# Two graphs per core through four graph layers: another fixed order of the steps, and other rules for filler matmuls

### What does this kernel compute?

```python
# layer 0: transformer block, 8 heads of 16, attention masked by adj
scores = jnp.where(allowed[:, None], jnp.einsum('bhqd,bhkd->bhqk', q * scale, k), -jnp.inf)
ctx = jnp.einsum('bhqk,bhkd->bhqd', jax.nn.softmax(scores, axis=-1), v)
x = _layernorm(x + ctx @ Wo.T + bo, ln1_g, ln1_b)
x = _layernorm(x + jax.nn.relu(x @ W1.T + b1) @ W2.T + b2, ln2_g, ln2_b)
# layer 1: relations 1..4, masks by value of adj
h = jnp.einsum('rbnm,bmd->rbnd', masks, x)
y = jnp.einsum('rbnd,rdo->bno', h, weight) + bias
# layer 2: one head of graph attention
e = leaky_relu(s1[:, :, None] + s2[:, None, :], 0.2)
y = softmax(where(adj > 0, e, NEG_INF)) @ Wh
# layer 3: the same with 4 heads of 32
logits = leaky_relu(l_src[:, :, None, :] + l_dst[:, None, :, :], 0.2)
out = einsum('bijh,bjhc->bihc', softmax(where(adj == 1, logits, NEG_INF)), h)
# around every layer: x = layernorm(x + layer(x, ...))
```

### What was edited?

The order is no longer made when the program is built. Two tables hold, for every step in the order of `all_needs()`, its planned start in hundredths of a microsecond (`STARTS`) and its engine (`ENGINES`); `in_order()` sorts by start. The release times, the tie rules and `URGENCY` go. The planned durations in `COSTS` are other ones for many steps. The load of the transposed adjacency of graph 0 now formally needs two steps of graph 1. Filler matmuls now go into planned gaps over 0.35 us, for 0.8 of the gap; that the buffer is free is asked as before. The operations themselves stay the same.

```diff
@@ -62,38 +62,33 @@
 
 TENSOR, SCALAR, VECTOR, GPSIMD = "tensor", "scalar", "vector", "gpsimd"
 COSTS = {
-    "score": {TENSOR: 0.22}, "turn": {TENSOR: 0.48}, "sum": {TENSOR: 1.02}, "ctx": {TENSOR: 0.62}, "ctxT": {TENSOR: 0.32},
-    "wo": {TENSOR: 0.55}, "x1T": {TENSOR: 0.27}, "up": {TENSOR: 0.87}, "down": {TENSOR: 0.88}, "rel": {TENSOR: 0.44},
-    "relout": {TENSOR: 0.88}, "y1T": {TENSOR: 0.26}, "targets": {TENSOR: 0.48}, "targets3": {TENSOR: 0.48}, "wh": {TENSOR: 0.52},
-    "sum2": {TENSOR: 1.0}, "y2T": {TENSOR: 0.25}, "h3": {TENSOR: 0.55}, "sum3": {TENSOR: 1.02},
+    "score": {TENSOR: 0.22}, "turn": {TENSOR: 0.48}, "sum": {TENSOR: 1.02}, "ctx": {TENSOR: 0.45}, "ctxT": {TENSOR: 0.4},
+    "wo": {TENSOR: 0.45}, "x1T": {TENSOR: 0.27}, "up": {TENSOR: 0.87}, "down": {TENSOR: 0.88}, "rel": {TENSOR: 0.44},
+    "relout": {TENSOR: 0.88}, "y1T": {TENSOR: 0.26}, "targets": {TENSOR: 0.45}, "targets3": {TENSOR: 0.45}, "wh": {TENSOR: 0.46},
+    "sum2": {TENSOR: 0.95}, "y2T": {TENSOR: 0.25}, "h3": {TENSOR: 0.55}, "sum3": {TENSOR: 1.02},
     "pv3T": {TENSOR: 0.12},
-    "exp": {SCALAR: 0.65}, "evac": {SCALAR: 0.49, VECTOR: 0.61}, "sums_out": {SCALAR: 0.33}, "ctxT_out": {SCALAR: 0.33},
-    "x1T_out": {SCALAR: 0.33}, "up_out": {SCALAR: 0.78, VECTOR: 0.79}, "split_hi": {SCALAR: 0.33},
-    "split_mid": {SCALAR: 0.36},
-    "rel_out": {SCALAR: 0.52, VECTOR: 0.62}, "y1T_out": {SCALAR: 0.33}, "wh_out": {SCALAR: 0.55, VECTOR: 0.5}, "y2T_out": {SCALAR: 0.33},
-    "targets_out": {SCALAR: 0.52}, "prelu": {SCALAR: 0.62}, "pv3": {SCALAR: 0.17},
+    "exp": {SCALAR: 0.62}, "evac": {SCALAR: 0.49, VECTOR: 0.61}, "sums_out": {SCALAR: 0.28}, "ctxT_out": {SCALAR: 0.28},
+    "x1T_out": {SCALAR: 0.28}, "up_out": {SCALAR: 0.8, VECTOR: 0.79}, "split_hi": {SCALAR: 0.31},
+    "split_mid": {SCALAR: 0.3},
+    "rel_out": {SCALAR: 0.52, VECTOR: 0.62}, "y1T_out": {SCALAR: 0.28}, "wh_out": {SCALAR: 0.55, VECTOR: 0.5}, "y2T_out": {SCALAR: 0.33},
+    "targets_out": {SCALAR: 0.52}, "prelu": {SCALAR: 0.63}, "pv3": {SCALAR: 0.22},
     "qk_hi": {SCALAR: 0.65}, "qk_mid": {SCALAR: 0.55}, "qk_rest": {VECTOR: 0.7}, "qk_lo": {VECTOR: 0.63},
-    "b3w": {VECTOR: 0.2}, "prep": {TENSOR: 0.8}, "prep_out": {VECTOR: 1.0}, "qk": {TENSOR: 0.95}, "select": {TENSOR: 0.66}, "sym": {TENSOR: 0.52}, "load_adjT": {GPSIMD: 0.9}, "augment": {GPSIMD: 0.4}, "adj_sum": {GPSIMD: 6.0},
+    "b3w": {VECTOR: 0.13}, "prep": {TENSOR: 0.57}, "prep_out": {VECTOR: 0.75}, "qk": {TENSOR: 1.0}, "select": {TENSOR: 0.66}, "sym": {TENSOR: 0.52}, "load_adjT": {GPSIMD: 0.8}, "augment": {GPSIMD: 0.35}, "adj_sum": {GPSIMD: 6.1},
     "select_out": {SCALAR: 0.52, VECTOR: 0.62}, "v": {TENSOR: 1.0},
     "v_out": {VECTOR: 0.6},
-    "mask": {VECTOR: 0.62}, "bias0": {VECTOR: 0.62}, "ctx_out": {VECTOR: 0.65},
-    "wo_out": {VECTOR: 0.45}, "stats": {VECTOR: 0.81}, "center": {VECTOR: 0.62}, "norm": {VECTOR: 0.55},
-    "down_out": {VECTOR: 0.45},
-    "split_rest": {VECTOR: 0.36}, "split_lo": {VECTOR: 0.36}, "rel_masks": {VECTOR: 0.6}, "relout_out": {VECTOR: 0.45},
-    "masks": {VECTOR: 1.4}, "h3_out": {VECTOR: 0.52},
-    "pv2": {VECTOR: 1.14}, "pv3_out": {VECTOR: 1.41}, "block_norm": {VECTOR: 0.27},
-    "rstd": {GPSIMD: 0.75}, "block_rstd": {GPSIMD: 0.65}, "residual0": {GPSIMD: 2.6},
+    "mask": {VECTOR: 0.61}, "bias0": {VECTOR: 0.62}, "ctx_out": {VECTOR: 0.65},
+    "wo_out": {VECTOR: 0.34}, "stats": {VECTOR: 0.71}, "center": {VECTOR: 0.54}, "norm": {VECTOR: 0.55},
+    "down_out": {VECTOR: 0.35},
+    "split_rest": {VECTOR: 0.42}, "split_lo": {VECTOR: 0.38}, "rel_masks": {VECTOR: 0.6}, "relout_out": {VECTOR: 0.34},
+    "masks": {VECTOR: 1.35}, "h3_out": {VECTOR: 0.52},
+    "pv2": {VECTOR: 1.03}, "pv3_out": {VECTOR: 1.3}, "block_norm": {VECTOR: 0.34},
+    "rstd": {GPSIMD: 0.73}, "block_rstd": {GPSIMD: 0.62}, "residual0": {GPSIMD: 2.85},
     "residual1": {GPSIMD: 0.7}, "residual2": {GPSIMD: 0.7}}
 HOP = 0.2
-RELEASE = {("qk", 0): 4.7, ("v", 0): 6.0, ("b3w", 0): 17.0, ("qk", 1): 15.0, ("v", 1): 15.0, ("adj_sum", 1): 41.0,
-           ("rel_masks", 0): 73.0, ("rel_masks", 1): 82.0, ("load_adjT", 0): 60.0, ("wo", 0): 30.0, ("residual1", 0): 66.0, ("down", 0): 68.0,
-           ("augment", 0): 70.0, ("residual0", 0): 30.0, ("residual0", 1): 34.0}
-TO_STACK = 17.0
-SYM_RELEASE = (9.5, 12.5, 15.0, 17.0)
 WARMING = 7
 HELD = 3
 PARTS = 3 * HALVES
-WARM_GAP, WARM_SHARE, WARM_COST = 0.8, 0.5, 0.215
+WARM_GAP, WARM_SHARE, WARM_COST = 0.35, 0.8, 0.215
 
 
@@ -122,7 +117,7 @@
 
         add("residual0", b, 0)
         if b == 0:
-            add("load_adjT", b, 0)
+            add("load_adjT", b, 0, ("qk_lo", 1, 1), ("adj_sum", 1, 0))
             biased = [add("bias0", b, c, add("sym", b, c)) for c in range(C)]
         else:
             biased = [add("bias0", b, 0, add("adj_sum", b, 0, ("residual0", 1, 0)))] * C
@@ -332,229 +327,106 @@
...
-def release(step):
-
-    stage, b, n = step
-    if stage == "sym":
-        return SYM_RELEASE[n]
-    if stage == "score" and b == 0 and n[2] >= G0:
-        return 23.2
-    return RELEASE.get((stage, b), 0.0)
...
-def plan():
...
+def in_order():
+
+    needs = list(all_needs())
+    start = {step: t / 100 for step, t in zip(needs, STARTS)}
+    name = {"t": TENSOR, "s": SCALAR, "v": VECTOR, "g": GPSIMD, "y": "sync"}
+    on = {step: name[e] for step, e in zip(needs, ENGINES)}
+    end = {step: start[step] + COSTS[step[0]][on[step]] for step in needs}
+    order, uses, turned, free_at = [], ([], []), [], 0.0
+    for step in sorted(needs, key=start.get):
...
-    while ready:
-        best = None
-        for step in ready:
-            stage, b, n = step
-            more = limits(step)
-            if more is None or any(s not in done for s in more):
-                continue
-            for engine, length in COSTS[step[0]].items():
-                start = max(free_at[engine], release(step))
-                for s in needs[step] + more:
-                    hop = TO_STACK if s == ("qk_lo", 1, 1) else HOP if engine_of[s] != engine else 0.05
-                    start = max(start, done[s] + hop)
-                if engine == VECTOR and step[0] == "evac":
-                    start += SPARED
-                name = name_of(stage, n)
-                urgency = way_from(step) + URGENCY.get(name, 0.0) + URGENCY.get(f"{name} {b}", 0.0)
-                urgency += HASTE if step[1] == 0 else 0.0
-                key = (round(start / SLACK), -urgency, start + length)
-                if best is None or key < best[0]:
-                    best = key, step, engine, start, length
-        _key, step, engine, start, length = best
-        stage, b, n = step
-        fill = int((start - free_at[TENSOR]) * WARM_SHARE / WARM_COST)
-        if engine == TENSOR and fill and 0 < free_at[TENSOR] < start - WARM_GAP and at.get("turn", 0) == 0:
-            order.append((free_at[TENSOR], TENSOR, "first_warm", 0, fill))
-        elif engine == TENSOR and fill and start - free_at[TENSOR] > WARM_GAP and at.get("turn", 0) >= 2:
-            k = at["turn"]
-            before = ("evac", tiles[k - 2][1], tiles[k - 2])
-            if before in done and done[before] + HOP < free_at[TENSOR]:
-                order.append((free_at[TENSOR], TENSOR, "warm", 0, (k, fill)))
...
-URGENCY = {
-    "adj_sum": 101, "adj_sum 0": -130.5, "adj_sum 1": 20, "augment": 8, "augment 0": 29.5, "augment 1": 37,
...
-SPARED = 0
-HASTE = 55
-SLACK = 0.042
-PLANNED, USES = plan()
+        if on[step] == TENSOR:
+            gap = start[step] - free_at
+            fill = int(gap * WARM_SHARE / WARM_COST)
+            if fill and gap > WARM_GAP and not turned and free_at > 0:
+                order.append((TENSOR, "first_warm", 0, fill))
+            elif fill and gap > WARM_GAP and len(turned) >= 2 and end["evac", turned[-2][1], turned[-2]] + HOP < free_at:
+                order.append((TENSOR, "warm", 0, (len(turned), fill)))
+            free_at = end[step]
+        for ring, opening in enumerate((opens, gat_opens)):
+            use = opening(stage, b, n)
+            if use:
+                uses[ring].append((b, use[0]))
+        if stage in ("turn", "back"):
+            turned.append(n)
+        order.append((on[step], *step))
+    return order, uses
+
+
+
+STARTS = [
+    4550, 4860, 1070, 1133, 1454, 1517, 2059, 2293, 3053, 3638, 500, 614, 698, 787, 868, 600, 714, 798, 887, 991,
+    961, 1041, 1124, 1204, 1225, 1305, 1291, 1371, 1388, 1468, 1572, 1706, 1686, 1787, 1800, 1888, 1768, 1888, 1964,
...
+    9293, 9575, 9633, 9337, 9531, 9667, 9711, 9755, 9799, 9857, 9843, 9887, 9931, 9975, 10019, 10063, 10121, 10107,
+    10243, 10342, 10381, 10457, 10628, 10331, 10419, 10518, 10557, 10633, 10721, 6518, 7287, 10860, 10905, 10977,
...
+    14043, 13888, 13932, 13976, 14068, 14112, 14156, 14232, 14248, 14336, 14443, 14482, 14558, 14769, 14472, 14560,
...
+    19227, 19307, 19423, 19476, 19499, 19634, 19711,
+]
+ENGINES = (
```

(92 more changed lines are left out.)

### Where does the old version spend its time?

The page is one execution under the profiler, slowest core; times in us unless marked ns, Lnnn a source line. Parts: engine busy times, 40 slices in busy tenths (PEclk is TensorE's granted clock), DMA queues, the critical chain, the costliest instruction groups (busy, mean ns, idle before and its releaser), DMA issues.

```text
span 209.4 us, 5347 instructions; the slowest of 8 cores (207.8 to 209.7 us)
## 1 busy us (share of the span) xinstructions
PE 187.2 (89%) x1808; PEld 135.3 (65%) x1808; DVE 171.1 (82%) x523; ACT 166.3 (79%) x346; POOL 49.3 (24%) x81
## 2 busy tenths in 40 slices
PE   6989999999999999999999989799999787767680
PEld 2436866678787878775488858364977575545450
DVE  6268999999998899994538798978786995899993
ACT  4658899989899898995315496279999998899970
POOL 8007001991121201223003306220031141010021
PEclk9999999999999999999999999999999999988998
DMA  3959999498994000000000000000000000000001
GB/s 101 147 179 128 136 202 263 91 87 169 112 203 71 2 3 2 3 5 0 0 3 0 0 0 5 0 0 5 0 3 14 13 16 0 0 14 3 2 16 38
DMA packets 8458, 10.64 MB, mean 51 GB/s; under 512 B 1296, under 2 KB 7184, under 8 KB 8432
## 3 DMA queue, kind: packets, MB, share of 16 engines
q1 hardware_dynamic: 5712, 7.02, 16.5%
q0 software_dynamic: 2432, 2.89, 10.0%
q10 hardware_dynamic: 288, 0.39, 0.6%
HBM read 10.30 MB, written 2.10 MB: 59 GB/s over the span
## 4 chain that ended last, share of the span: by engine, by line
PE 49%; DVE 18%; ACT 16%; issue 13%; DMA 2%; POOL 0%; POOLq 0%; DVEq 0%; ACTq 0%
PE tr_ps L974 13%; PE acc_ps L987 7%; ACT probs L1251 6%; PE work_ps L1101 5%; PE work_ps L1081 5%; DVE masked L1446 4%; PE scores_ps L1018 4%; ACT masked L1308 4%; PE work_ps L1070 3%; ACT probsT L1256 3%; DVE probsT L1452 2%; DMA xT_s<-xT_in 2%; PE gat_ps L1018 2%; PE work_ps L948 2%; PE work_ps L927 2%
## 5 line engine op out<-in xcount | busy, mean ns | idle before, releaser
L974 PE MATMUL tr_ps<-ident,probs 128*128 128x128 f32 x416 | 63.7, 279 | 8.6 <-ACT probs L1251 7.0
L974 PEld LDWEIGHTS tr_ps<-ident,probs 128*128 128x128 f32 x416 | 47.8, 142 | 24.2 <-ACT probs L1251 14.4
L1256 ACT ACTIVATE probsT<-tr_ps 128x512 f32<-128x512 f32 x74 | 42.6, 593 | 5.4 <-PE tr_ps L974 4.9
L1246 ACT ACTIVATE probs<-masked,negmax 128x512 f32<-128x512 f32 x64 | 44.7, 721 | 2.4 <-DVE negmax L1446 1.8
L1446 DVE CUSTOM_DVE_ANT_0 masked<-scores_ps,bias 128x512 f32<-128x512 f32 x51 | 34.5, 686 | 4.1 <-PE scores_ps L1018 2.5
L858 POOL TENSOR_TENSOR rstd<-mv,half_neg 128x2 f32<-128x2 f32 x16 | 12.7, 794 | 71.9 <-DVE mv L1480 71.8
L1251 ACT ACTIVATE probs<-masked 128x512 f32<-128x512 f32 x40 | 28.6, 717 | 0.2
L1101 PE MATMUL work_ps<-stack,y_parts 128*128 128x512 bf16 x96 | 23.8, 379 | 1.5 <-DVE y_parts L1568 0.5
L1308 ACT ACTIVATE masked<-masked,st 128x513 f32<-128x513 f32 x32 | 21.9, 719 | 0.7 <-DVE masked L1446 0.7
L1452 DVE COPY probsT<-tr_ps 128x512 f32<-128x512 f32 x30 | 20.4, 686 | 0.5 <-PE tr_ps L974 0.4
L865 POOL TENSOR_TENSOR rstd<-mv,half_neg 128x1 f32<-128x1 f32 x16 | 9.2, 574 | 46.7 <-DVE mv L1488 46.7
(11 more groups left out here) (223 smaller groups left out, 332.8 us busy)
## 6 DMA issues: line engine op xcount, KB each, us to landing
stack<-parts_d SPq DMA_DIRECT2D x42, 64.0 KB, 4.2
parts_d<-scratch SPq DMA_DIRECT2D x12, 128.0 KB, 4.1
adj_s<-adj_in POOLq DMA_DIRECT2D x2, 512.0 KB, 11.2
adjT_s<-adjT_in POOLq DMA_DIRECT2D x2, 512.0 KB, 11.5
rest_s<-rest_w_in SPq DMA_DIRECT2D x1, 901.0 KB, 7.7
more_s<-more_w_in SPq DMA_DIRECT2D x1, 578.0 KB, 12.0
x_s<-x_in SPq DMA_DIRECT2D x2, 256.0 KB, 15.1
out<-x_s SPq DMA_DIRECT2D x8, 64.0 KB, 1.6
```

The costliest lines, as they stand in the source:

```text
L974: ins = nc.tensor.transpose(tr[t % 2][:, c * P:(c + 1) * P], probs[:, t % DEEP, c * P:(c + 1) * P], ident[:])
L1246: nc.scalar.activation(probs[:, t % DEEP, :], masked[:, t % DEEP, 0:N], ACT.Exp, bias=negmax[:, t:t + 1], scale=-1.0).then_inc(exp_done, 1)
L1256: nc.scalar.activation(probsT[:, t % TURNED_DEEP], chunks(tr[t % 2]), ACT.Copy).then_inc(evac_act, 1)
```

### How long did it take before?

| | |
|---|---|
| time, median of 3 runs | 211.4 us (211.3 to 211.41) |
| span of the profiled execution (slowest core) | 209.7 us |
| spans of the 8 cores | 207.8 to 209.7 us |
| PE busy | 188.1 us (90%) |
| VectorE (DVE) busy | 171.1 us (82%) |
| ScalarE (ACT) busy | 166.5 us (79%) |
| chain that ended last, by engine | PE 42%, DVE 16%, ACT 16%, issue 13%, DMA 7%, SyncE's queue 4% |
| PE clock granted, mean of the core | 0.980 |

### What was expected?

No single engine was taken to bound the whole: TensorE nearly always busy until about 120 us, then chains of short steps between engines. 3.1 + 1.0 + 0.5 = 4.6 us, from 211.4 to 206.8 us, between 203.3 and 211.0.

### Faster or slower?

The kernel now needs 1.1% more time.

The kernel became slower by 1.1%: 213.84 us (median; 213.1 to 214.35) against 211.41 us of the kernel before in the same runs, a ratio of 1.0111 with a 95% interval of 1.0086 to 1.0136.

The account below looks back on a forecast made before the run.

Parts of the forecast that it names:

- the allowance for the plan's errors: Graph 1's layer 1: some 60% of the plan's 5.2 us counted, 3.1 us, as fixed 0.2 us between engines is short of many waits.
- its way to a slower result: Fillers ahead of real matmuls, new-order stalls: twelve delays of 0.2 us beside lost hand-overs, 213.5 us; chance of slower 0.15.
- The step on the order: Graph 1's layer 1 ends sooner by the new order, 3.1 us; new order of layers 2 and 3, another 0.5 us.
- the 0.5 us of the later layers: Layers 2 and 3: their new order should give back another 0.5 us.
- The step on the clock: TensorE near 188 us: half speed loses 1.95 us; more fillers in the pauses ahead give back about 1 us.

### Why was the prediction wrong?

The forecast was 206.8 us, 4.6 us faster, in a range of 203.3 to 211.0, and the kernel takes 213.84 us, 2.4 us slower than the 211.41 of the kernel before.

**The main cause is one pair of steps in GpSimd's order.** The new order puts the load of graph 0's transposed adjacency, which waits until graph 1's whole stack has landed, ahead of the rstd of graph 0's first layer norm. On core 6 GpSimd waited 11.53 us for the stack, to 58.8 us; the rstd, whose input was ready at 53.6 us, started at 59.6; VectorE waited 4.20 us for it, and PE 2.01 us for VectorE. With this pair exchanged and nothing else, the new order took 208.65 us, 3.0 us less than the 211.68 of the kernel before in the same runs; with the pair exchanged the other way, the old order took 217.57 us instead of 211.68. So the stall costs 5.2 us in the new order and 5.9 us in the old one (5.6 us in the new order with the filler rule of before: 213.95 against 208.38).

**The step that failed** is the allowance for the plan's errors. The forecast took 60% of the 5.2 us that the plan promised at layer 1 and treated what is missing as a lag spread over many small waits; its way to a slower result was twelve delays of 0.2 us by fillers and lost hand-overs. The real error is in one place: one planned start that the trace rules out, which cost 5.2 us. The sign was in the trace of before: there the load started at 59.3 us after 2.80 us of waiting for the stack, and the new table has it at 48.6, ahead of a step planned for 52.4. The load could not start before the stack had landed, and the rstd behind it on GpSimd could not either, though its input was there. The old plan was told to release this load at 60.0 us, a line that the diff takes away. Comparing that one table entry with the one timeline row would have shown the stall. The forecast's way to the other side named stalls of the new order, but as twelve small delays, and its 213.5 us lies near the measured 213.84 by luck: twelve times 0.2 us on 211.4 would make 213.8 already, and the loss was one long wait of 5.2 us against a gain of some 3 us.

The Trainium skill, Trainium Architecture — The Big Picture, section Inside one NeuronCore, says that each engine has its own instruction stream and that the engines synchronise only through semaphores. This case's trace agrees: while GpSimd waited 11.53 us in its stream for a DMA, PE and VectorE went on until they needed its result; the rstd behind the load, which does not need that DMA, started at 59.6 us with its input ready at 53.6.

**The step on the order was right in mechanism, and near in size partly by luck.** It credited the new order with 3.1 us at layer 1 and 0.5 us later, 3.6 us in all. Without the stall, with the filler rule of before, the new order took 208.38 us against 211.68, 3.3 us less. The neighbour sums of layer 1 of graph 1, whose end the table puts at about 142.0 us, end at 145.1 us on the slowest core of the run with the load behind the rstd (old order: 148.4), 3.4 us sooner. So the plan promised 6.4 us there, not the 5.2 us that the forecast took from an earliest end of 147.2, and 3.4 of them came, 53%; the 60% had no row behind it, and the two errors offset each other. Nothing of the 0.5 us of the later layers shows: that run was 3.0 us faster in all. In PE's timeline, first that run:

```profile
139.28 4.05 PE L973 MATMUL work_ps<-stack,y_parts 128*128 128x512 bf16 x18
143.60 1.46 PE L973 MATMUL work_ps<-stack,y_parts 128*128 128x512 bf16 x6
```

then the kernel before:

```profile
143.09 4.48 PE L1101 MATMUL work_ps<-stack,y_parts 128*128 128x512 bf16 x20
147.85 0.59 PE L1101 MATMUL work_ps<-stack,y_parts 128*128 128x512 bf16 x2
```

and the kernel after, where the stall has turned the lead into a lag of 2.3 us (150.78 against 148.44):

```profile
145.00 4.05 PE L973 MATMUL work_ps<-stack,y_parts 128*128 128x512 bf16 x18
149.32 1.46 PE L973 MATMUL work_ps<-stack,y_parts 128*128 128x512 bf16 x6
```

**The step on the clock failed in full.** It took 1 us for fillers that keep the clock up near 190 us. They are worth nothing in time: 211.34 against 211.37 us with the new filler rule on the old order (44 fillers instead of 18), and 208.65 against 208.38 in the new order without the stall (34 instead of 12). The chain of the run with the load behind the rstd still shows half speed (1.2 instead of 2.4 GHz) near 186 us, then full speed for the same amount of work:

```profile
185.54 1.87 PE gat_ps L859 x32
...
191.78 1.01 PE scores_ps L859 x32
```

The granted clock says the same: from 180 to 190 us it was below 0.91 on six of the eight cores of the kernel before and on six of the run with the load behind the rstd and its 34 fillers. Over all cores and executions the fillers did raise its mean in the old order, from 0.987 to 0.991, and the time stayed. The Trainium skill, TensorE: Matmul & The Clock Gate, section Wait — 56ns, not 53.3ns?, gives 1.2 GHz cold and 2.4 GHz warm for the PE clock; the 1.87 and 1.01 us above, a ratio of 1.85, agree with about that.

**Part of the stall's price goes with the clock; how much stays open.** With PE short of work around 58 to 61 us, core 6 was granted 0.66 from 60 to 70 us, where the kernel before had 1.00, and four transposes then took 1.09 us. Two cores of the same execution compare better. On core 7 VectorE waited 3.56 us for the rstd, the granted clock from 60 to 70 us stayed 1.00, and the span was 207.1 us; on core 3 it waited 3.51 us, the clock was 0.83, and the span was 209.2 us. VectorE's timeline and the window of all engines (the last three numbers are clock, DMA share and GB/s), core 7:

```profile
59.27 0.61 DVE L1388 SCALAR_TENSOR_TENSOR x<-x,rstd,more_s 128x128 f32<-128x128 f32 x2 [3.56 <-POOL rstd L730]
```

```profile
60.00:70.00 10.00, 9.41 (x94) 7.10 (x97) 9.72 (x29) 8.70 (x18) 1.72 (x2) 1.00 0.33 54
```

and core 3:

```profile
59.70 0.61 DVE L1388 SCALAR_TENSOR_TENSOR x<-x,rstd,more_s 128x128 f32<-128x128 f32 x2 [3.51 <-POOL rstd L730]
```

```profile
60.00:70.00 10.00, 9.21 (x57) 7.40 (x61) 8.30 (x27) 7.10 (x14) 0.00 (x0) 0.83 0.39 58
```

With about the same wait, over 0.4 us later, the core with the lower clock ended 2.1 us later. In the old order with the load ahead of the rstd the like pair differs by 1.3 us (2.73 us of waiting at 1.00, span 212.1 us; 3.37 us at 0.83, 213.4 us). No run held the clock up through the stall with all else equal, so a split of the 5.2 us into wait and clock is not shown. Also open is why core 1 had its stack sooner, at 54.2 us, while the other cores of that execution had it from 55.8 to 60.2 us. Its SyncE issued the 32 transfers from 35.9 to 51.3 us and they landed after 2.3 us (median), against 38.4 to 54.1 us and 3.3 us on core 6; what delayed the other cores is not shown.

### What carries over to other kernels?

Before crediting a new order with the times of its plan, look in each engine's order for steps that wait for a DMA, and hold their planned start against the landing time in the trace; a step planned ahead of its data blocks everything behind it on that engine, however light the engine is loaded (GpSimd was busy 24% of the span). When a release time like the 60.0 us of this load is taken out of a planner, the dependence has to carry the landing time instead; here the diff added a dependence on the last split of the stack, and the table still put the load 10 us ahead of the landing. And look at the cores' spans: the kernel before kept them within 1.9 us of each other in all 20 executions of it in the experiments, and with the stall they lay 4.2 to 7.9 us apart in four executions, each core waiting for its own stack.

### What did the runs show of the hardware that was not expected?

One operation of 0.75 us on GpSimd, which was busy 24% of the span, started late behind a DMA wait and cost the kernel 5.2 us, and cores with nearly the same wait (3.56 and 3.51 us) ended 2.1 us apart where one was granted 1.00 and the other 0.83 from 60 to 70 us. And 26 more filler matmuls, of 379 ns each as recorded (median), in pauses of PE changed the time by at most 0.2% either way; they raised the mean granted clock only from 0.987 to 0.991, and between 180 and 190 us it was below 0.91 on six of eight cores before and on six with them.
